# First matmul layer of the closing expert stage: eight block products become seven by Strassen's scheme

**Trace summary.** One profiled execution on the slowest core, in us unless ns is written; L12 is line 12 of the kernel. 1 busy time (PEld: TensorE's weight loads), 2 busy tenths in 40 slices (PEclk: granted clock), 3 DMA queues, 4 the chain that ended last, 5 costly groups with the idle time before them and its releaser, 6 DMA issues. The chain is left out here.

```text
span 2894.5 us, 54404 instructions
## 1 busy us (share of the span) xinstructions
PE 2332.1 (81%) x13474; PEld 1756.1 (61%) x13474; DVE 2153.3 (74%) x9221; ACT 1776.6 (61%) x6107; POOL 1606.7 (56%) x1675
## 2 busy tenths in 40 slices
PE   7746777777777777777777777777777999999998
PEld 5635666566656666665656656666654666666666
DVE  5538889898898988989988999889894343343434
ACT  4537777777877877778777787777772221221221
POOL 6767777777777777777777777777730000000000
PEclk9977889988899888898998999888898999999999
DMA  9977666666666666666666666666643222212222
GB/s 330 378 255 211 183 186 186 185 186 193 181 192 186 187 188 184 188 190 187 189 184 188 189 183 189 189 185 189 186 128 117 88 66 80 86 60 87 68 77 69
DMA packets 320825, 490.00 MB, mean 169 GB/s; under 512 B 74158, under 2 KB 226778, under 8 KB 320516
## 3 DMA queue, kind: packets, MB, share of 16 engines
q0 software_dynamic: 79760, 228.10, 29.8%
q1 hardware_dynamic: 240180, 257.44, 28.1%
q10 hardware_dynamic: 576, 1.12, 0.1%
HBM read 394.32 MB, written 92.15 MB: 168 GB/s over the span
## 5 line engine op out<-in xcount | busy, mean ns | idle before, releaser
L846 POOL DMA_INDIRECT rows<-table,idx x1543 | 1491.0, 966 | 481.3 <-issue 408.3
L934 PE MATMUL bank<-msg,oh 128*128 128x260 f32 x3324 | 847.8, 410 | 1.4 <-DVE acc L1620 1.1
L934 PEld LDWEIGHTS bank<-msg,oh 128*128 128x128 f32 x3324 | 671.1, 206 | 199.8 <-ACT xln L1261 28.3
L1153 ACT ACTIVATE msg<-rows,we 128x65 f32<-128x65 f32 x1888 | 474.8, 334 | 0.2
L993 PE MATMUL bank<-ident_b,ohT 128*128 128x128 bf16 x1666 | 154.7, 264 | 305.7 <-ACT oh L1146 98.5
L1469 DVE TENSOR_TENSOR msg<-rows,bank 128x520 f32<-128x520 f32 x595 | 381.6, 677 | 0.5 <-DVEq L113 0.2
L1294 ACT ACTIVATE msg<-bank,b_sb 128x512 f32<-128x512 f32 (+1 forms) x200 | 134.4, 678 | 353.6 <-PE bank L1040 336.6
L1040 PE MATMUL bank<-rows 128*128 128x512 f32 x768 | 335.5, 594 | 3.2 <-DMA rows<-in_L_ffn_W 3.2
L1050 PE MATMUL bank<-rows,msg 128*128 128x256 f32 x1536 | 336.6, 378 | 0.0
L993 PEld LDWEIGHTS bank<-ident_b,ohT 128*128 128x128 bf16 x1666 | 130.8, 119 | 320.6 <-DVE rden L1633 182.3
L1720 DVE TENSOR_TENSOR rows<-bank,msg 128x512 f32<-128x512 f32 x49 | 31.6, 686 | 392.7 <-PE bank L1050 390.5
(11 more groups left out here) (219 smaller groups left out, 4095.7 us busy)
## 6 DMA issues: line engine op xcount, KB each, us to landing
dst_b<-dst SPq DMA_DIRECT2D x121, 448.0 KB
rows<-table,idx POOLq DMA_INDIRECT x1543
tab_w<-table SPq DMA_DIRECT2D x120, 134.5 KB
xe<-x_src SPq DMA_DIRECT2D x122, 128.0 KB
x_w<-in_x_rows SPq DMA_DIRECT2D x120, 128.0 KB
xn_rows<-xn SPq DMA_DIRECT2D x120, 128.0 KB
xn_cols<-xn_t SPq DMA_DIRECT2D x120, 128.0 KB
x_mid<-x_o SPq DMA_DIRECT2D x119, 128.0 KB
```

Of the source, the lines that this page charges most:

```text
L846: pool.indirect_dma_start(rows[0:n, slot, t, :], None, table, bass.IndirectOffsetOnAxis(ap=idx[slot][0:n, t:t + 1], axis=0), bounds_check= ...
L934: mm = pe.matmul(psA, oh[:, of, t, :], msg[:, of, t, :], start=(t == 0), stop=(t == TILES - 1))
L1153: ins = act.activation(head_cols(msg[:, s, t, :])[:, h, :], head_cols(rows[:, at.slot(), t, 0:HC1])[:, h, :], ACT.Copy, scale=we[:, t, h:h ...
```

**Old kernel.**

| | before |
|---|---|
| median of the timed runs | 2896.95 us |
| the profiled execution's own time | 2896.38 us |
| span of its profile | 2894.5 us |
| TensorE busy, share of the span | 2332.1 us, 81% |
| VectorE / ScalarE / GpSimd busy | 2153.3 / 1776.6 / 1606.7 us |
| 2300 to 2400 us: TensorE / VectorE / ScalarE / GpSimd busy | 100.00 / 34.06 / 20.90 / 0.00 us |
| 2300 to 2400 us: granted TensorE clock | 1.00 |
| 2800 to 2894 us: TensorE busy, clock | 84.18 us, 0.97 |

**Computes.**

```python
def _L0_ffn_ref(x, Wr, br, W1, b1, W2, b2, gamma, beta):
    ...
    top_w, top_i = jax.lax.top_k(rw_tok, K)
    top_w = jax.nn.softmax(top_w, axis=-1)
    xf = x.reshape(N, D)
    h = jax.nn.gelu(jnp.einsum('nd,edf->enf', xf, W1) + b1[:, None, :], approximate=False)
    y = jnp.einsum('enf,efd->end', h, W2) + b2[:, None, :]
    w_dense = jnp.zeros((N, E), x.dtype).at[jnp.arange(N)[:, None], top_i].add(top_w)
    out = jnp.einsum('ne,end->nd', w_dense, y).reshape(B, S, D)
    out = _layer_norm(out + x, gamma, beta)
    return out
```

**Change tried.** For the 24 whole groups the first layer becomes a 2 by 2 block product: the two 128-row blocks of inputs, pairs of 128-feature blocks of W1, and two halves of 256 rows. There are four such pairs (m = 0 to 3), and each takes seven products of 256 columns in place of eight. Four sums of W1 blocks are made once by VectorE, and four sums of the input halves once a group by GpSimd. The products accumulate in the two halves of a PSUM bank, of which the second opens with `start=False`; ScalarE copies three intermediate results to SBUF, VectorE adds them to later ones, and Gelu reads either PSUM or SBUF. VectorE's closing work of a group is split: the residual at the start of the next group, the rest after the new sums. The loops of VectorE are unrolled. The last, short group has its own counters and is otherwise as before.

```diff
+            pool3.credit(pool)
+            pool.wait_ge(s_once, 4)
+            for g in range(GROUPS - 1):
...
+                pe3.wait(pool, "P4_3", at, -1)
+                pool3.mark("T1", pool.tensor_tensor(fx_c[:, 0, :], b12, b11, ALU.subtract))
+                pool.tensor_tensor(fx_c[:, 2, :], b22, b12, ALU.subtract)
...
             def group(at, at3):
...
-                for f in range(2 * KF):
...
-                    for k in range(KD):
-                        mm = pe.matmul(u, w1_sb[:, e, k, fk * P:(fk + 1) * P], fxT[:, at3.slot(), k, :],
-                                       start=(k == 0), stop=(k == KD - 1))
-                    pe3.mark(HID[f], mm)
+                for m in range(PF):
+                    pe.wait_ge(s_fw1[m // 2][m % 2], 16)
+                    pe3.mark(f"P1_{m}", pe.matmul(psAl[m], block_of(0, 0, m), x0[0], start=True, stop=True))
+                for m in range(PF):
+                    mm = pe.matmul(psBe[m // 2][:, m % 2, :], block_of(0, 1, m), x0[1], start=True, stop=True)
+                    if m % 2:
+                        pe3.mark(f"P2_{m // 2}", mm)
+                pool3.wait(pe, "T4", at)
+                pe.wait_ge(s_setup, N_COMBOS)
+                for m in range(PF):
+                    act3.wait(pe, f"p1_{m}", at)
+                    pe3.mark(f"P5_{m}", pe.matmul(psGa[m], combo(0, m), fx_c[:, 0, :], start=False, stop=True,
+                                                  skip_group_check=True))
+                for m in range(PF):
+                    act3.wait(pe, f"p5_{m}", at)
+                    pe3.mark(f"P6_{m}", pe.matmul(psAl[m], combo(1, m), fx_c[:, 1, :], start=False, stop=True,
+                                                  skip_group_check=True))
+                for m in range(PF):
+                    act3.wait(pe, f"u2_{m}", at)
+                    pe3.mark(f"P7_{m}", pe.matmul(psAl[m], combo(2, m), fx_c[:, 2, :], start=False, stop=True,
+                                                  skip_group_check=True))
+                for m in range(PF):
+                    dve4.wait(pe, f"c22_{m}", at)
+                    pe3.mark(f"P4_{m}", pe.matmul(psAl[m], block_of(1, 1, m), fx_c[:, 3, :], start=False, stop=True,
+                                                  skip_group_check=True))
+                for m in range(PF):
+                    act3.wait(pe, f"c21_{m}", at)
+                    pe3.mark(f"P3_{m}", pe.matmul(psGa[m], combo(3, m), x1[1], start=False, stop=True,
+                                                  skip_group_check=True))
...
-                        if q == 0:
-                            act3.wait(pe, HID[f], at)
+                        if q == QB // 2 and f % 2 == 0:
+                            act3.wait(pe, f"c12_{f // 2}", at)
...
+                for m in range(PF):
+                    pe3.wait(act, f"P1_{m}", at)
+                    act3.mark(f"p1_{m}", act.activation(hT[:, 2 * m, 0:HG], psAl[m], ACT.Copy))
+                for m in range(PF):
+                    pe3.wait(act, f"P5_{m}", at)
+                    act3.mark(f"p5_{m}", act.activation(hT[:, 2 * m + 1, HG:], psGa[m], ACT.Copy))
+                for m in range(PF):
+                    pe3.wait(act, f"P6_{m}", at)
+                    act3.mark(f"u2_{m}", act.activation(hT[:, 2 * m, HG:], psAl[m], ACT.Copy))
+                for m in range(PF):
+                    if m % 2 == 0:
+                        dve4.wait(act, f"c11_{m // 2}", at)
+                    act3.mark(f"c11_{m}", act.activation(hT[:, 2 * m, 0:HG], hT[:, 2 * m, 0:HG], ACT.Gelu, bias=bias(0, m)))
+                for m in range(PF):
+                    pe3.wait(act, f"P4_{m}", at)
+                    act3.mark(f"c21_{m}", act.activation(hT[:, 2 * m + 1, 0:HG], psAl[m], ACT.Gelu, bias=bias(1, m)))
...
+            def halves(at):
...
+                    dve4.mark(f"c11_{j}", dve.tensor_tensor(h, psBe[j], h, ALU.add))
+                for m in range(PF):
+                    pe3.wait(dve, f"P7_{m}", at)
+                    dve4.mark(f"c22_{m}", dve.tensor_tensor(hT[:, 2 * m + 1, HG:], psAl[m], hT[:, 2 * m + 1, HG:], ALU.add))
+                for m in range(PF):
+                    pe3.wait(dve, f"P3_{m}", at)
+                    dve4.mark(f"c12_{m}", dve.tensor_tensor(hT[:, 2 * m, HG:], psGa[m], hT[:, 2 * m, HG:], ALU.add))
...
+            link(dve.tensor_tensor(w1_c[:, 0, :, :, :], a21, a22, ALU.add))
+            link(dve.tensor_tensor(w1_c[:, 1, :, :, :], w1_c[:, 0, :, :, :], a11, ALU.subtract))
+            link(dve.tensor_tensor(w1_c[:, 2, :, :, :], a11, a21, ALU.subtract))
+            link(dve.tensor_tensor(w1_c[:, 3, :, :, :], a12, w1_c[:, 1, :, :, :], ALU.subtract))
+            assert done[0] == N_COMBOS
             dve.wait_ge(s_fw2, 64)
...
+            for g in range(GROUPS - 1):
+                at = At(0, 2, g)
+                if g:
+                    summed(*groups(g - 1), lambda: pe3.wait(dve, "out", at, -1))
+                halves(at)
+                if g:
+                    finished(*groups(g - 1))
```

More of the change, by code:

```diff
@@ L321, in build @@
         fxT = part(flat_rows, 3 * slot_size, 3, KD, GROUP)
+        HG, PF = GROUP // 2, KF
+        assert KD == 2 and KF % 2 == 0 and PF == 4
+        w1_c = part(flat_oh, 0, 4, 2, KF // 2, P)
+        fx_c = part(flat_oh, 4 * KF * P, 4, HG)
         assert 3 * QB * D <= slot_size and slot_size + 2 * n_w + 2 * QB * D <= 3 * slot_size
@@ L383, in build, with each @@
         HID = [f"h{i}" for i in range(2 * KF)]
+        def each(name, n=4):
+            return " ".join(f"{name}_{i}" for i in range(n))
         dve3 = Ticks(sem("dve3"), "res b2 st2 mv2 " + " ".join(ROOT) + " gam normed out", 2)
-        act3 = Ticks(sem("act3"), " ".join(HID), 2)
-        pe3 = Ticks(sem("pe3"), " ".join(HID) + " out", 2)
+        act3 = Ticks(sem("act3"), " ".join(map(each, ("p1", "p5", "u2", "c11", "c21", "c22", "c12"))), 2)
+        pe3 = Ticks(sem("pe3"), " ".join((each("P1"), each("P2", 2), each("P5"), each("P6"), each("P7"), each("P4"), each("P3"), "out")), 2)
+        dve4 = Ticks(sem("dve4"), " ".join((each("c11", 2), each("c22"), each("c12"))), 2)
+        pool3 = Ticks(sem("pool3"), "T1 T2 T4", 2)
+        fin_pe3 = Ticks(sem("fin_pe3"), " ".join(HID) + " out", 0)
+        fin_act3 = Ticks(sem("fin_act3"), " ".join(HID), 0)
         sp3 = Ticks(sem("sp3"), "stored", 3)
@@ L403, in build @@
         psN = bank[7][:, 0:KD * (P + 1)].rearrange("p (k n) -> p k n", k=KD)
-        psU = [bank[i][:, :] for i in (2, 3, 4, 5)]
+        psU = [bank[i][:, :] for i in range(PF)]
+        psAl, psGa = [u[:, 0:HG] for u in psU], [u[:, HG:] for u in psU]
+        psBe = [bank[i][:, :].rearrange("p (m n) -> p m n", m=2) for i in (4, 5)]
         psY = [bank[i][:, :].rearrange("p (q d) -> p q d", d=D) for i in (6, 7)]
@@ L416, in build @@
         N_TOP = N_EXP[2] + 3
-        N_EXPERT = N_TOP + 5
+        N_COMBOS = N_TOP + 5
+        N_EXPERT = N_COMBOS + 4
         WTOP = 9
@@ L854, in _ @@
             gather(behind(total)[0], -2, 1, repeated=True, cell=3, tiles=LAST_TILES)
+            pool3.credit(pool)
+            pool.wait_ge(s_once, 4)
+            for g in range(GROUPS - 1):
+                at, at3 = At(0, 2, g), At(0, 3, g)
+                b11, b21 = [fxT[:, at3.slot(), k, 0:HG] for k in range(KD)]
+                b12, b22 = [fxT[:, at3.slot(), k, HG:] for k in range(KD)]
+                pool.wait_ge(s_fx[at3.slot()], at3.landed(3))
+                pe3.wait(pool, "P4_3", at, -1)
+                pool3.mark("T1", pool.tensor_tensor(fx_c[:, 0, :], b12, b11, ALU.subtract))
+                pool.tensor_tensor(fx_c[:, 2, :], b22, b12, ALU.subtract)
+                pool3.wait(pool, "T1", at)
+                pool3.mark("T2", pool.tensor_tensor(fx_c[:, 1, :], b22, fx_c[:, 0, :], ALU.subtract))
+                pool3.wait(pool, "T2", at)
+                pool3.mark("T4", pool.tensor_tensor(fx_c[:, 3, :], b21, fx_c[:, 1, :], ALU.subtract))
         @block.tensor
@@ L1029, in group @@
             def group(at, at3):
-                pe.wait_ge(s_fx[at3.slot()], at3.landed(3))
-                for f in range(2 * KF):
[L1032 to L1038, removed]
-                    for k in range(KD):
-                        mm = pe.matmul(u, w1_sb[:, e, k, fk * P:(fk + 1) * P], fxT[:, at3.slot(), k, :],
-                                       start=(k == 0), stop=(k == KD - 1))
-                    pe3.mark(HID[f], mm)
+                x0, x1 = [fxT[:, at3.slot(), k, 0:HG] for k in range(KD)], [fxT[:, at3.slot(), k, HG:] for k in range(KD)]
@@ new lines, in block_of, with combo @@
+                def block_of(i, k, m):
+                    e, h = divmod(m, KF // 2)
+                    return w1_sb[:, e, k, (2 * h + i) * P:(2 * h + i + 1) * P]
+                def combo(c, m):
+                    e, h = divmod(m, KF // 2)
+                    return w1_c[:, c, e, h, :]
+                pe.wait_ge(s_fx[at3.slot()], at3.landed(3))
```

(68 more changed lines are left out.)

**Outcome.** The kernel now needs 1.1% less time.

The changed kernel takes 2865.35 us (median of four runs, 2861.32 to 2866.65) against 2897.99 us for the kernel before in the same comparison: ratio 0.9888, 95% interval 0.9877 to 0.9900. A second comparison gave 2865.33 against 2896.42 us, ratio 0.9892 (0.9876 to 0.9909).

The account below looks back on a forecast made before the run. The prediction took TensorE to bound the closing stage: 2897 us, less 39 for products saved, plus 5 for handover stalls and 3 for the first group, gives 2866 us, range 2857 to 2884 us.

Parts of the forecast that it names:

- The products saved: First layer, closing stage: 28 products at 0.433 us take 12.13 us, 1.62 us less a group, 39 us over 24 groups.
- The stall of the handovers: Ring of handovers between ScalarE and TensorE around P3: 0.2 us of stall a group, 5 us in all.
- the table load that the forecast kept out of its likeliest case: ScalarE's loop opening with Copy under another table: a second load ahead of c11, 12 x 1.1 us, 2879 us.
- The price of that load: Second table load ahead of c11, where ScalarE sets the pace: 12 x 1.1 us, giving 2879 us.
- 0.47 us an operation: ScalarE's 28 operations a group near 474 ns each; 13 of them needed between P5's first result and P3.
- the forecast's 0.1 us: Start of P3: ScalarE ready at 10.3 us into the group, TensorE there at 10.4 us.
- The first group: First group gains nothing: VectorE sums W1, scales W2, then makes c11, about 1 us later; 3 us lost.
- The way to end slower: Copy and Gelu exchange tables every group, two 1.28 us loads on the chain: 23 us more, 2920 us; slower 0.07.
- The forecast's terms: Closing stage: 39 us off for products, 5 us back for handover stalls, 3 us back for the first group.

Follow-up runs that it names:

- the kernel with the early start: Changed kernel with a Gelu opening ScalarE's loop, plus P1/P2 paired, four unread early products, W2's weighting behind c22; 2860.32 us, ratio to before 0.9873.

**Why the prediction was right, and which step in it was not.**

The forecast was 2866 us, and the kernel took 2865.35 us against 2897.99 us. The main cause of the gain is the one that it named: TensorE sets the time of the closing stage, and the first layer of each whole group now has 28 products of 256 columns where the kernel before did the work of 32. Each is worth 0.43 us. With four products a group put back in and nothing else changed the kernel took 2909.09 us, and its stage outside the first group grew by 39.68 us, 0.431 us a product.

**The products saved, forecast 39 us.** The distance from group to group fell from 27.61 to 25.95 us wherever nothing stalls, 1.66 us a group and 38.3 us over the 23 groups behind the first. Right. Two other sources were excluded: the kernel before with its products cut into halves of 256 columns took 2898.84 us (ratio 1.0007, 0.9997 to 1.0016), and with VectorE's loop unrolled 2897.88 us (1.0003, 0.9993 to 1.0012).

**The stall of the handovers, forecast 5 us, as 0.2 us of latency in each group.** The size was near and the cause wrong; this is the step that failed. Without the second table load TensorE was busy 100.00 of 100 us, so the handovers between the engines cost nothing. What stalls is the table load that the forecast kept out of its likeliest case and named beside it: the body of ScalarE's loop, two groups long, opens with Copy and has a load there, and Gelu needs another one ahead of c11, its first use in each turn. That makes P3, the last products of the first layer, wait for ScalarE and costs 0.67 us in each of 11 groups behind the first, 7.4 us. With one single-column Gelu put at the head of the loop's body the second load went away and the stage outside the first group fell by 7.35 us; the kernel took 2856.56 us beside 2865.33 us for the changed one, and 2859.54 us in another comparison.

**The price of that load, forecast 1.1 us each and 2879 us in all.** Too high, because ScalarE's work was priced at 0.47 us an operation, the mean length of one row. Rows that follow each other overlap: a Gelu with its bias lasts 0.50 us, but from the first of four to the first of the next four it is 1.59 us (c22 at 2509.86, c12 at 2511.45 us), 0.40 us each. Where no load stands between them, the twelve operations from the first copy of P5's results to c21 take 4.99 us (2503.01 to 2508.19 us, less 0.19 us of waiting), 0.42 us each. So ScalarE was ahead of TensorE by 0.76 us when P3 came up and not by the forecast's 0.1 us. The load puts c11 off by 1.43 us, of which 0.67 us reach TensorE. Three copies in the same place, with one load only (2864.32 us), put c11 off by 0.92 us and cost 0.16 us a group; both give the same 0.76 us. The forecast's 2866 us was thus helped by two errors that nearly cancel: it left out the load, and it put the handovers too high.

**The first group, forecast 3 us lost against a full gain.** It took 17.31 us to its second layer, against 15.32 before, and against the 1.62 us it should have gained that is 3.6 us lost; in a second profile 16.28 us, 2.6 us lost. The reason given, VectorE's weighting of W2 ahead of c11, is one of two limits. In the first profile TensorE itself was late: 8.01 us for the eight products ahead of P5, at a granted clock of 0.52, with 0.98 us of waiting for parts of W1. In the second, P4 waited 1.04 us for VectorE. In the kernel with one table load, P2's products issued right behind P1's started P5 1.2 us earlier, moved the wait to P4, 1.17 us, and left 17.04 us where it had been 16.99 us (one run, 2861.05 us). Four products ahead of W1's arrival, which had the clock up by then, and the weighting of W2 put behind c22 as well left 17.15 us (2860.32 us), since P5 then waited 2.06 us for VectorE's sums of W1 and ran at a clock of 0.56. The 15.32 us of before is one profile; the kernel before with VectorE's loop unrolled took 15.87 us, so the loss is known to about 1 us.

**The way to end slower, Copy and Gelu exchanging tables in every group, 2920 us.** It did not come: each turn of the loop of two groups has two loads, 24 in the 24 groups and not 48, since Copy in the turn's second group ran without one; and the load at the turn's head lies in ScalarE's idle time.

The sum over the stage, from the first product of its first layer to the start of the last group, by the first profile: 38.3 us less for the products, 7.4 us back for the loads, 2.0 us for the first group, so 28.9 us less, and the stretch measured fell by 28.94 us, from 664.29 to 635.35 us; in the second profile it fell by 29.97 us. The medians fell by 32.6 and 31.1 us in two comparisons. The 1 to 4 us between that and the stage can lie only ahead of the first product, or in executions that were not profiled. That product's time spreads over 9 us from profile to profile (2205.14 to 2209.93 us in three of kernels of the old form, 2200.64 to 2208.55 us in nine of the new). Whether the change gains there or the executions merely differ is open; the one thing seen there, below, costs time. The forecast's terms take 31 us off. That they come within 1 us of the time measured is partly luck: the stage gave 1 to 2 us less, and something outside it made that up.

The second layer and the last group did not change: 13.86 us a group, and 24.3 us from the start of the last group to the end in both.

**What to carry to other kernels.**

When an engine is full for a whole stage, count its instructions at their measured spacing first, and then look for the one handover chain whose slack is shortest; a delay costs only what exceeds that slack, so measure the slack with a delay of known length. When a loop's body on ScalarE opens with Copy and goes on to Gelu, look whether a table is loaded twice in a turn, as here: open the body with the function that needs its own table. Price a stream of operations by the distance of their starts and not by the length of a row. A start-up that waits for data, for sums of that data and for the clock has several limits close together, and taking away one moves the wait to the next.

**What the runs showed of the hardware.**

A table load put ScalarE's work off by little more than its own row, which is 1.28 us long: c11, which follows it, came 1.43 us later than without it, and of that 0.67 us reached TensorE. The Trainium skill, page ScalarE: Activation LUTs, section What ACT_TABLE_LOAD costs, gives about 1283 ns for the load, with which the trace agrees, and about 1380 ns of draining on top, 2.66 us in all; here the delay is 1.43 us in all, and the measurement decides.

GpSimd and VectorE slowed each other. The first group's sums of inputs run on GpSimd while VectorE computes the routing, which all later work waits for. In the profile of the changed kernel:

```profile
2194.45 0.72 POOL L879 TENSOR_TENSOR oh<-rows 128x256 f32<-128x256 f32 x1
...
2194.65 0.54 DVE L1862 TENSOR_SCALAR rt<-rt 1x8 f32<-1x8 f32 x1
2195.13 0.63 POOL L881 TENSOR_TENSOR oh<-rows,oh 128x256 f32<-128x256 f32 x1
...
2195.53 0.15 DVE L1866 TENSOR_REDUCE rt<-rt 1x1 f32<-1x8 f32 x1 [0.34 <-ACT rt L1341]
...
2195.85 0.64 POOL L883 TENSOR_TENSOR oh<-rows,oh 128x256 f32<-128x256 f32 x1
2195.90 0.60 DVE L1868 TENSOR_SCALAR rt<-rt 1x8 f32<-1x8 f32 x1
...
2198.16 0.22 DVE L1862 TENSOR_SCALAR rt<-rt 1x8 f32<-1x8 f32 x1
```

The same operation on eight elements took 0.54 us beside GpSimd and 0.22 us alone, and the routing from its first sum to the broadcast weights went from 6.45 to 7.14 us. Each slow row ended with the GpSimd row beside it (2195.19 and 2195.17 us, 2196.50 and 2196.49 us), while a TENSOR_REDUCE beside GpSimd kept its 0.15 us. The two slow rows stand in all nine profiles of the new form, and in none of the three of the old form, which has no sums on GpSimd. In the other direction GpSimd's last sum took 1.57 us when it met VectorE's bias addition and 0.64 us when it did not; nobody waits for it. That the engines contend is read from coincidence in time: no run moved the routing or the sums. One run did bring other VectorE work beside GpSimd's sums, the two instructions that weight b2 when they stood behind c22, and they took 0.80 and 0.84 us where they take 0.35 and 0.48 us in the changed kernel.

In the kernel with the early start TensorE's granted clock was 1.00 over the first products and over the 2.06 us without any that followed, and 0.56 in the next 3.23 us, when it had work again: the four products of P5 took 3.23 us and not 1.73 us.
